# First attention chunk of a macaron layer: tile loads, two tiles normalised by VectorE, a PSUM bank for each half's transposes, scores' low part last

## The chip, the cores and the metric

One NeuronCore of a Trainium2 chip runs the whole program as one launch; the other cores are idle. The metric is the device time of one execution in microseconds (us). The engines are TensorE (PE; its weight loads are listed apart as PEld), VectorE (DVE), ScalarE (ACT), GpSimd (POOL), and SyncE (SP), which issues most of the transfers. They run their own instruction streams and wait for each other only on semaphores.

## The reference

The input is 8 x 512 tokens of 256 numbers. Three blocks follow each other:

```
x = x + 0.5 * moe(layernorm(x))      # 8 experts, top 2, capacity 1.25, gelu(a) * g
x = x + attn(layernorm(x))           # parameter attention
x = x + 0.5 * moe(layernorm(x))

attn(u):  s = u @ key.T              # key: 1024 x 256
          g = gelu(s)
          w = g / norm(g) * sqrt(1024)
          return w @ value           # value: 1024 x 256
```

Everything is float32. The kernel keeps that precision by splitting the operands of its large products into a high and a low part: a product is then high x high + high x low + low x high (`PRODUCTS`, line 55).

## The kernel before

The 4096 tokens are 32 tiles of 128 (`T`), and four tiles are a chunk (`CT`, 8 chunks, `CH`). In the first expert block the sums of x and the experts' results are kept in a tensor in device memory, `token_sums`: GpSimd gathers rows of it, VectorE adds a result, and GpSimd scatters them back. When the last of these stores has landed, SP loads the sums back to the tensor `x` in SBUF, chunk by chunk (lines 269 and 270, 512 KB each, one semaphore `x_back[c]` for each chunk), and then issues the loads of the first weights of the next expert block (line 271).

Attention then runs over the chunks. Before the scores of a chunk can start, its input has to be normalised, transposed and split:

- VectorE takes statistics of each tile (`back_stats`, which calls `norm_stats`, line 890) and forms mean and variance (`norm_var`, lines 892 to 897); GpSimd raises the variance to the power -0.5 and forms the shift (`power_a`, lines 316 and 323).
- ScalarE applies scale and shift to the four tiles (`norm_a`, line 752, which calls `norm_apply`, line 742) and writes `xn`.
- TensorE transposes the chunk in two halves of 128 columns (`lna_transposes`, line 652, four transposes each), both into the same PSUM bank, `TP` (bank 6). The second half may therefore start only when the first half has been read out.
- ScalarE copies a half to the high part of `aT` (`lna_hi`, line 830), then VectorE subtracts it from the bank to get the low part (`lna_lo`, line 1137), which also frees the bank (`axT_ready`). `aT` and the ring of gelu results live in the tensor `w_hl`, so the rows of the trace name that tensor.

The scores of one step (`scores`, line 660) are six matmuls: for each of the three products the two halves. A chunk has eight such steps of 128 keys. For the first step of a chunk TensorE waits for both low parts (line 663).

For the chunks after the first, these steps are written into the running loop of the chunk before (lines 696 to 725 on TensorE, with the same order on the other engines), so that they lie beside its matmuls. For the first chunk there is nothing to lie beside: the calls stand ahead of the loop, in lines 692 to 695 on TensorE, 834 to 836 on ScalarE, 1154 to 1156 on VectorE and 486 and 487 on GpSimd. The order on each engine is the one in which the program is written; nothing reorders it. On VectorE, the statistics of chunk 1 are taken in the first two steps of the loop, behind the low part of the gelu (lines 1163 to 1169).

Of the kernel before, what the change touches and what calls it, by code (L numbers as in the profile page):

```python
# [57 lines left out]
def macaron_kernel(nc, x_in, key_in, val_in, wg_in, w_in, w_out, out):  # L58
# [15 lines left out]
    with ExitStack() as ctx:  # L74
# [110 lines left out]
        gate_loaded = [sem(f"gate_loaded{q}") for q in range(4)]  # L185
        x_back = [sem(f"x_back{c}") for c in range(CH)]
        sums_stored = sem("sums_stored")
        sum_loaded = [sem(f"sum_loaded{b}") for b in range(2)]
# [14 lines left out]
        def xnT_of(r):  # L203

            return act[:, 0:KT, :] if r < CH and r % 2 else xnT

        def xn_slot(r):
# [11 lines left out]
        def _(sp):  # L219
# [47 lines left out]
            for b in range(2):  # L267
                sp.wait_ge(slot_stored[b], 32 * (LAYER_CHUNKS // 2) + 32)
            for c in range(CH):
                sp.dma_start(x[:, CT * c:CT * (c + 1), :], sums_v[0][c]).then_inc(x_back[c], 16)  # L270
# [243 lines left out]
        def _(pe):  # L514
# [137 lines left out]
            def lna_transposes(c, kt, free):  # L652
                if kt == 0:
                    pe.wait_ge(lna_ready, c + 1)
                pe.wait_ge(*free)
                for t in range(CT):
                    mm = nc.tensor.transpose(TP[:, t * P:(t + 1) * P], xn[:, c % 2, t, kt * P:(kt + 1) * P], ident[:])
                mm.then_inc(atp_done, 1)

            def scores(n):  # L660
                c, st = divmod(n, ST)
                if st == 0:
                    pe.wait_ge(axT_ready, KT * (c + 1))
                if n >= 2:
                    pe.wait_ge(agelu_done, n - 1)
                for m, (a, b) in enumerate(PRODUCTS):
                    for kt in range(KT):
                        mm = nc.tensor.matmul(bank[n % 2][:], keyT[:, a, kt, st * P:(st + 1) * P], aT[:, c % 2, b, kt, :],  # L668
                                              start=(m == 0 and kt == 0), stop=(m == 2 and kt == KT - 1))
                mm.then_inc(scores_done, 1)  # L670
# [20 lines left out]

            tp_free = (xT_ready, LAYER_CHUNKS)
            for kt in range(KT):
                lna_transposes(0, kt, tp_free)
                tp_free = (axT_ready, kt + 1)
            for c in range(CH + 3):
# [35 lines left out]
        def _(act_e):  # L732
# [5 lines left out]

            def norm_apply(kind, chunk, slot, ready):

                for t in range(CT):
                    ins = nc.scalar.activation(xn[:, slot, t, 0:D], x[:, CT * chunk + t, :], ACT.Identity,  # L742
                                               bias=shift[:, kind, t:t + 1], scale=rstd[:, kind, t:t + 1])
# [11 lines left out]
            def norm_a(c):  # L755

                act_e.wait_ge(rstda_ready, c + 1)
                if c >= 2:
                    act_e.wait_ge(atp_done, KT * (c - 1))
                norm_apply(0, c, c % 2, lna_ready)  # L760

# [68 lines left out]
            def lna_hi(c, kt):  # L830
                act_e.wait_ge(atp_done, KT * c + kt + 1)
                nc.scalar.copy(aT[:, c % 2, HI, kt, :], TP[:]).then_inc(axT_hi, 1)

# [46 lines left out]
        def _(dve):  # L880
# [219 lines left out]
            def back_stats(c, ts):  # L1100
                dve.wait_ge(x_back[c], 16)
                for t in ts:
                    ins = norm_stats(0, CT * c + t)
                return ins
# [32 lines left out]
            def lna_lo(c, kt):  # L1137
                dve.wait_ge(axT_hi, KT * c + kt + 1)
                nc.vector.tensor_tensor(aT[:, c % 2, LO, kt, :], TP[:], aT[:, c % 2, HI, kt, :].bitcast(F32),  # L1139
                                        ALU.subtract).then_inc(axT_ready, 1)  # L1140
# [12 lines left out]

            norm_var_a(0, back_stats(0, range(CT)))
            for kt in range(KT):
                lna_lo(0, kt)
# [65 lines left out]
```

## Time and profile before

| what | value |
|---|---|
| time, median of 3 executions | 1157.88 us (1157.46 to 1163.14) |
| the profiled execution's own time | 1157.6 us |
| its span, first to last instruction | 1155.8 us |
| TensorE busy, matmuls | 1027.0 us, 89% |
| TensorE busy, weight loads | 991.0 us, 86% |
| VectorE busy | 793.4 us, 69% |
| GpSimd busy | 693.1 us, 60% |
| ScalarE busy | 418.0 us, 36% |

The span is 1.8 us shorter than the execution's own time; this rest lies around it. Busy time of TensorE is from the first matmul's start to a modelled end, so a busy engine may still be one that works at its lower clock. In the page's strip of 40 slices TensorE is near its full share in most slices and low in four places: at the start, where the first routing is worked out, around 490 to 510 us, between the first expert block and attention, and around 765 to 775 us, ahead of the second expert block.

### The profile page before, as it was taken

Reading aid. Unit: us, or ns where it says so; the run is one execution under the profiler, and the core shown is the slowest. Engines: PE = TensorE matmul, PEld = TensorE weight load, DVE = VectorE, ACT = ScalarE, POOL = GpSimd, SP = SyncE. Lnnn points to the kernel's source line nnn. Section 1 sums busy time; section 2 is a strip of 40 time slices with the busy share of each in tenths; the row PEclk is TensorE's granted clock in tenths of the full one; section 3 lists DMA queues with packets and bytes.
Section 4 is the critical chain, followed back from the end, with each engine's and each line's share of the span. In section 5 each row is a group of like instructions: output and inputs, shape, how many; then the busy total and the mean of one; then the engine's idle time right before and its main releaser. Section 6 shows DMA issues by size and latency. Waiting matters only on the chain.

```text
span 1155.8 us, 22617 instructions
## 1 busy us (share of the span) xinstructions
PE 1027.0 (89%) x7922; PEld 991.0 (86%) x7922; DVE 793.4 (69%) x2382; ACT 418.0 (36%) x844; POOL 693.1 (60%) x728
## 2 busy tenths in 40 slices
PE   4754999999899999859999999449999999999996
PEld 3653999999899999849899999339999999999996
DVE  4987777777577776625566665577676776777764
ACT  3532322222222232147777776323222232222221
POOL 3435667667666677515454454457676776676764
PEclk9955999999999999969999999659999999999998
DMA  9522343332333322160111111123333324422320
GB/s 327 176 63 84 61 127 95 118 124 73 118 89 113 128 79 79 57 200 20 37 38 37 38 37 41 52 91 56 125 99 118 95 77 132 140 78 87 89 63 9
DMA packets 68543, 106.10 MB, mean 92 GB/s; under 512 B 20836, under 2 KB 51560, under 8 KB 68400
## 3 DMA queue, kind: packets, MB, share of 16 engines
q0 software_dynamic: 23680, 56.62, 16.5%
q1 hardware_dynamic: 44784, 48.44, 13.3%
q8 instruction: 48, 0.79, 0.3%
q14 instruction: 31, 0.25, 0.1%
HBM read 81.98 MB, written 37.95 MB: 104 GB/s over the span
## 4 chain that ended last, share of the span: by engine, by line
PE 65%; issue 8%; POOL 5%; DMA 5%; DVE 5%; ACT 1%; POOLq 0%; DVEq 0%; SPq 0%
PE bank L585 31%; PE bank L598 16%; PE bank L668 7%; PE bank L679 6%; PE bank L567 2%; DMA io<-token_sums,cur_out 2%; DMA token_sums<-io,cur_out 1%; POOL token_sums L395 1%; POOL io L386 1%; POOL rows L370 1%; PE bank L530 1%; POOL oh_code L340 1%; DVE io L1077 1%; DMA normed_tokens<-half_gate 1%; POOL w_hl L348 1%
## 5 line engine op out<-in xcount | busy, mean ns | idle before, releaser
L585 PE MATMUL bank<-xT,w_hl 128*128 128x256 f32 x3840 | 523.9, 286 | 4.9 <-DVE xT L1029 2.8
L585 PEld LDWEIGHTS bank<-xT,w_hl 128*128 128x128 f32 x3840 | 487.4, 193 | 5.9 <-DVE xT L1029 3.6
L787 ACT ACTIVATE act<-bank 128x256 f32<-128x256 f32 x320 | 122.9, 384 | 542.8 <-PE bank L585 541.3
L598 PE MATMUL bank<-w_hl,m_ring 128*128 128x256 f32 x1920 | 284.0, 284 | 11.4 <-DVE m_ring L1062 10.7
L598 PEld LDWEIGHTS bank<-w_hl,m_ring 128*128 128x128 f32 x1920 | 252.9, 192 | 14.7 <-DVE m_ring L1062 13.3
L1058 DVE TENSOR_TENSOR act<-act,bank 128x256 f32<-128x256 f32 x320 | 133.6, 418 | 126.4 <-ACT act L787 126.2
L370 POOL DMA_INDIRECT rows<-normed_tokens,cur_in x160 | 160.7, 1005 | 71.4 <-issue 33.3
L1062 DVE TENSOR_TENSOR m_ring<-act,m_ring 128x256 fp32r<-128x256 f32 x320 | 137.5, 430 | 10.9
L497 POOL TENSOR_TENSOR sqsum<-sqsum,sq 128x512 f32<-128x512 f32 x56 | 72.6, 1296 | 92.0 <-ACT sq L857 91.8
L386 POOL DMA_INDIRECT io<-token_sums,cur_out x80 | 84.3, 1054 | 49.0 <-DMA token_sums<-io,cur_out 26.2
L386 POOL DMA_INDIRECT io<-out_x,cur_out x80 | 84.3, 1054 | 46.9 <-DMA out_x<-io,cur_out 23.8
L1077 DVE SCALAR_TENSOR_TENSOR io<-bank,slot_gate,io 128x256 f32<-128x256 f32 x160 | 69.6, 476 | 58.6 <-DMA io<-token_sums,cur_out 25.0
L1060 DVE CAST m_ring<-act 128x256 fp32r<-128x256 f32 x320 | 100.9, 315 | 11.0
L395 POOL DMA_INDIRECT token_sums<-io,cur_out x80 | 85.7, 1071 | 35.0 <-issue 23.2
L1164 DVE TENSOR_TENSOR w_hl<-act,w_hl 128x512 fp32r<-128x512 f32 x64 | 48.7, 761 | 82.0 <-ACT w_hl L848 82.0
L395 POOL DMA_INDIRECT out_x<-io,cur_out x80 | 83.9, 1048 | 35.0 <-issue 22.3
L679 PEld LDWEIGHTS bank<-val,w_hl 128*128 128x128 f32 x768 | 100.2, 190 | 5.0
L668 PE MATMUL bank<-w_hl,keyT 128*128 128x512 f32 x384 | 103.0, 405 | 1.4 <-DVE w_hl L1139 1.4
L679 PE MATMUL bank<-val,w_hl 128*128 128x256 f32 x768 | 101.9, 283 | 0.0
L668 PEld LDWEIGHTS bank<-w_hl,keyT 128*128 128x128 f32 x384 | 69.3, 193 | 13.8 <-DVE w_hl L1139 1.8
L316 POOL TENSOR_TENSOR rstd<-var,neg_half 128x4 f32<-128x4 f32 x32 | 33.3, 1041 | 56.2 <-DVE var L897 52.8
L742 ACT ACTIVATE xn<-x,shift,rstd 128x256 f32<-128x256 f32 x96 | 49.8, 590 | 37.1 <-POOL shift L323 37.1
(131 smaller groups left out, 1029.7 us busy)
## 6 DMA issues: line engine op xcount, KB each, us to landing
w_raw<-in_L_ffn_W_in SPq DMA_DIRECT2D x16, 1024.0 KB, 5.4
normed_tokens<-xn SPq DMA_DIRECT2D x16, 516.0 KB, 4.0
w_raw<-in_L_ffn_W_out SPq DMA_DIRECT2D x16, 512.0 KB, 7.0
x<-in_L_attn_inputs SPq DMA_DIRECT2D x8, 512.0 KB, 7.8
x<-token_sums SPq DMA_DIRECT2D x8, 512.0 KB, 7.5
out_x<-x SPq DMA_DIRECT2D x8, 512.0 KB, 2.9
rows<-normed_tokens,cur_in POOLq DMA_INDIRECT x160, 3.7
io<-token_sums,cur_out POOLq DMA_INDIRECT x80
```

Of the source, the lines that this page charges most:

```text
L370: nc.gpsimd.indirect_dma_start(out=slot_in[q % IN_BUFS][:, s, :], out_offset=None, in_=xnorm, in_offset=bass.IndirectOffsetOnAxis(ap=cur_i ...
L386: nc.gpsimd.indirect_dma_start(out=sum_rows[q % 2][:, s, :], out_offset=None, in_=sums[layer], in_offset=bass.IndirectOffsetOnAxis(ap=cur_ ...
L395: nc.gpsimd.indirect_dma_start(out=sums[layer], out_offset=bass.IndirectOffsetOnAxis(ap=cur_out[:, q // CPE, n:n + 1], axis=0), in_=sum_ro ...
L585: mm = nc.tensor.matmul(bank[s % 4][:, half * SW:(half + 1) * SW], w_in_hl[:, (q // CPE) % 2, a, kt, f0:f0 + P], xT[:, q % 2, c, kt, 0:SW] ...
L598: mm = nc.tensor.matmul(bank[4 + q % 2][:, sl * D:(sl + 1) * D], m_ring[:, s % 4, a, sl * P:(sl + 1) * P], w_out_hl[:, q // CPE, c, ft, :] ...
L668: mm = nc.tensor.matmul(bank[n % 2][:], keyT[:, a, kt, st * P:(st + 1) * P], aT[:, c % 2, b, kt, :], start=(m == 0 and kt == 0), stop=(m = ...
L679: mm = nc.tensor.matmul(bank[2 + 2 * (c % 2) + t // 2][:, (t % 2) * D:(t % 2 + 1) * D], ring[:, n % RING, a, t * P:(t + 1) * P], val[:, b, ...
L787: nc.scalar.activation(m_act[:, s % 4, :], bank[s % 4][:, 0:SW], ACT.Gelu).then_inc(gelu_done, 1)
L1058: nc.vector.tensor_tensor(h, h, bank[s % 4][:, SW:2 * SW], ALU.mult).then_inc(hid_done, 1)
L1060: nc.vector.tensor_copy(m_ring[:, s % 4, HI, :], h).then_inc(hid_hi, 1)
L1062: nc.vector.tensor_tensor(m_ring[:, s % 4, LO, :], h, m_ring[:, s % 4, HI, :].bitcast(F32), ALU.subtract).then_inc(hid_ready, 1)
L1077: ins = nc.vector.scalar_tensor_tensor(sum_rows[q % 2][:, sl, :], bank[4 + q % 2][:, sl * D:(sl + 1) * D], slot_gate[:, q % 2, sl:sl + 1], ...
```

## The change

Five edits, all for the first attention chunk; the others keep their code.

1. SP loads chunk 0 of `x` by four transfers of one tile (128 KB), each with a semaphore of its own, in place of one of 512 KB; VectorE waits for a tile ahead of that tile's statistics.
2. ScalarE normalises tiles 0 and 1; VectorE waits for scale and shift and normalises tiles 2 and 3 with a `tensor_scalar`. TensorE waits for both.
3. The transposes of the second half go to bank 4, so they wait for no read-out of the first half.
4. The first step of scores waits for the two high parts only, and its order of products is changed, so that the two matmuls with the low part of `aT` come last; TensorE waits for the low parts ahead of these.
5. `lna_hi` and `lna_lo` read the bank that belongs to the half.

```diff
--- before.py
+++ after.py
@@ -184,6 +184,8 @@
         gate_masked, gate_picked = sem("gate_masked"), sem("gate_picked")
         gate_loaded = [sem(f"gate_loaded{q}") for q in range(4)]
         x_back = [sem(f"x_back{c}") for c in range(CH)]
+        x_back_tile = [sem(f"x_back_tile{t}") for t in range(CT)]
+        lna_dve = sem("lna_dve")
         sums_stored = sem("sums_stored")
         sum_loaded = [sem(f"sum_loaded{b}") for b in range(2)]
         keyT_psum, keyT_hi, keyT_ready, val_ready = sem("keyT_psum"), sem("keyT_hi"), sem("keyT_ready"), sem("val_ready")
@@ -204,6 +206,10 @@
 
             return act[:, 0:KT, :] if r < CH and r % 2 else xnT
 
+        def lna_bank(c, kt):
+
+            return bank[4] if c == 0 and kt == 1 else TP
+
         def xn_slot(r):
 
             return r % XN if r < CH else 2 + r % 2
@@ -266,7 +272,9 @@
             sp.wait_ge(w_split, E * PIECES)
             for b in range(2):
                 sp.wait_ge(slot_stored[b], 32 * (LAYER_CHUNKS // 2) + 32)
-            for c in range(CH):
+            for t in range(CT):
+                sp.dma_start(x[:, t, :], sums_v[0][0][:, t, :]).then_inc(x_back_tile[t], 16)
+            for c in range(1, CH):
                 sp.dma_start(x[:, CT * c:CT * (c + 1), :], sums_v[0][c]).then_inc(x_back[c], 16)
             load_weights(0)
             for c in range(CH):
@@ -652,18 +660,25 @@
             def lna_transposes(c, kt, free):
                 if kt == 0:
                     pe.wait_ge(lna_ready, c + 1)
-                pe.wait_ge(*free)
+                if kt == 0 and c == 0:
+                    pe.wait_ge(lna_dve, 1)
+                if free:
+                    pe.wait_ge(*free)
                 for t in range(CT):
-                    mm = nc.tensor.transpose(TP[:, t * P:(t + 1) * P], xn[:, c % 2, t, kt * P:(kt + 1) * P], ident[:])
+                    mm = nc.tensor.transpose(lna_bank(c, kt)[:, t * P:(t + 1) * P], xn[:, c % 2, t, kt * P:(kt + 1) * P], ident[:])
                 mm.then_inc(atp_done, 1)
 
             def scores(n):
                 c, st = divmod(n, ST)
-                if st == 0:
+                if n == 0:
+                    pe.wait_ge(axT_hi, KT)
+                elif st == 0:
                     pe.wait_ge(axT_ready, KT * (c + 1))
                 if n >= 2:
                     pe.wait_ge(agelu_done, n - 1)
-                for m, (a, b) in enumerate(PRODUCTS):
+                for m, (a, b) in enumerate(PRODUCTS if n else (PRODUCTS[0], PRODUCTS[2], PRODUCTS[1])):
+                    if n == 0 and m == 2:
+                        pe.wait_ge(axT_ready, KT)
                     for kt in range(KT):
                         mm = nc.tensor.matmul(bank[n % 2][:], keyT[:, a, kt, st * P:(st + 1) * P], aT[:, c % 2, b, kt, :],
                                               start=(m == 0 and kt == 0), stop=(m == 2 and kt == KT - 1))
@@ -689,10 +704,9 @@
                                           start=True, stop=True)
                 mm.then_inc(sumsq_done, 1)
 
-            tp_free = (xT_ready, LAYER_CHUNKS)
-            for kt in range(KT):
-                lna_transposes(0, kt, tp_free)
-                tp_free = (axT_ready, kt + 1)
+            lna_transposes(0, 0, (xT_ready, LAYER_CHUNKS))
+            lna_transposes(0, 1, None)
+            tp_free = (axT_ready, KT)
             for c in range(CH + 3):
                 for st in range(ST):
                     n = c * ST + st
@@ -736,9 +750,9 @@
                     act_e.wait_ge(logits_done, r - 1 if r < CH else r)
                 nc.scalar.copy(xnT_of(r)[:, kt, :], TP[:]).then_inc(xnT_ready, 1)
 
-            def norm_apply(kind, chunk, slot, ready):
-
-                for t in range(CT):
+            def norm_apply(kind, chunk, slot, ready, tiles=range(CT)):
+
+                for t in tiles:
                     ins = nc.scalar.activation(xn[:, slot, t, 0:D], x[:, CT * chunk + t, :], ACT.Identity,
                                                bias=shift[:, kind, t:t + 1], scale=rstd[:, kind, t:t + 1])
                 ins.then_inc(ready, 1)
@@ -757,7 +771,7 @@
                 act_e.wait_ge(rstda_ready, c + 1)
                 if c >= 2:
                     act_e.wait_ge(atp_done, KT * (c - 1))
-                norm_apply(0, c, c % 2, lna_ready)
+                norm_apply(0, c, c % 2, lna_ready, range(CT) if c else range(2))
 
             def gate_exps(layer):
                 act_e.wait_ge(exp_in, layer + 1)
@@ -829,7 +843,7 @@
 
             def lna_hi(c, kt):
                 act_e.wait_ge(atp_done, KT * c + kt + 1)
-                nc.scalar.copy(aT[:, c % 2, HI, kt, :], TP[:]).then_inc(axT_hi, 1)
+                nc.scalar.copy(aT[:, c % 2, HI, kt, :], lna_bank(c, kt)[:]).then_inc(axT_hi, 1)
 
             norm_a(0)
             for kt in range(KT):
@@ -1098,8 +1112,11 @@
                     back(NPAIR - 1, s)
 
             def back_stats(c, ts):
-                dve.wait_ge(x_back[c], 16)
+                if c:
+                    dve.wait_ge(x_back[c], 16)
                 for t in ts:
+                    if c == 0:
+                        dve.wait_ge(x_back_tile[t], 16)
                     ins = norm_stats(0, CT * c + t)
                 return ins
 
@@ -1136,7 +1153,7 @@
 
             def lna_lo(c, kt):
                 dve.wait_ge(axT_hi, KT * c + kt + 1)
-                nc.vector.tensor_tensor(aT[:, c % 2, LO, kt, :], TP[:], aT[:, c % 2, HI, kt, :].bitcast(F32),
+                nc.vector.tensor_tensor(aT[:, c % 2, LO, kt, :], lna_bank(c, kt)[:], aT[:, c % 2, HI, kt, :].bitcast(F32),
                                         ALU.subtract).then_inc(axT_ready, 1)
 
             def norm_var_a(c, ins):
@@ -1152,6 +1169,10 @@
                     x[:, CT * c + t, :], ALU.mult, ALU.add)
 
             norm_var_a(0, back_stats(0, range(CT)))
+            dve.wait_ge(rstda_ready, 1)
+            for t in range(2, CT):
+                ins = nc.vector.tensor_scalar(xn[:, 0, t, 0:D], x[:, t, :], rstd[:, 0, t:t + 1], shift[:, 0, t:t + 1], ALU.mult, ALU.add)
+            ins.then_inc(lna_dve, 1)
             for kt in range(KT):
                 lna_lo(0, kt)
```

## Rows read from the trace of the kernel before

**Rows 1.** Cores: span and mean granted clock of TensorE.
```profile
core 0: 1155.8 us, clock 0.940
```

**Rows 2.** Windows: stretch; busy PE, PEld, DVE, ACT, POOL; clock; DMA share, GB/s.
```profile
480.00:500.00 20.00, 6.46 (x52) 6.06 (x51) 7.53 (x25) 1.31 (x4) 7.45 (x8) 0.76 0.40 130
500.00:510.00 10.00, 5.46 (x16) 4.00 (x17) 1.38 (x2) 3.12 (x7) 0.00 (x0) 0.50 1.05 356
600.00:700.00 100.00, 99.12 (x680) 90.52 (x679) 67.20 (x242) 73.47 (x134) 47.10 (x46) 1.00 0.13 43
```

**Rows 3.** Chain that ended last, 492 to 512 us: start, length, what.
```profile
492.18 3.85 DMA x<-token_sums
...
496.06 1.42 DVE stats L890 x4
...
498.24 1.06 POOL rstd L316
...
499.61 2.08 ACT xn L742 x4
...
501.73 1.13 PE bank L657 x4
...
502.88 0.59 ACT w_hl L832
...
503.50 0.70 DVE w_hl L1139
...
506.76 4.91 PE bank L668 x12
```

**Rows 4.** Line 270's first two issues: duration min/median/max in ns; issue to landing.
```profile
L270 SPq DMA_DIRECT2D x<-token_sums x2: 372/437/502, 492.2 to 492.6; - x2
DMA to landing us min/median/max: 3.9/4.5/5.1
```

**Rows 5.** Timeline of SP: the fourth and fifth issue of line 270.
```profile
493.70 1.27 SPq L270 DMA_DIRECT2D x<-token_sums  x2
```

**Rows 6.** Line 249, 32 KB transfers: duration in ns; issue to landing.
```profile
L249 SPq DMA_DIRECT2D token_gates<-half_gate x2: 332/332/332, 108.7 to 772.6; - x2
DMA to landing us min/median/max: 1.4/1.4/1.5
```

**Rows 7.** Tile x: durations in ns, min/median/max, of all statistics and normalisations.
```profile
L890 DVE BATCH_NORM_STATS2 stats<-x x96: 401/410/431, 5.0 to 730.7; 128x6 f32<-128x256 f32 x96
L742 ACT ACTIVATE xn<-x,shift,rstd x96: 584/588/605, 8.6 to 734.7; 128x256 f32<-128x256 f32 x96
```

**Rows 8.** Timeline: statistics of two tiles of chunk 1 on VectorE.
```profile
511.62 0.75 DVE L890 BATCH_NORM_STATS2 stats<-x 128x6 f32<-128x256 f32 x2
```

**Rows 9.** Groups by line on VectorE, 128x256 float32: busy us, mean ns, idle.
```profile
L1060 DVE CAST m_ring<-act 128x256 fp32r<-128x256 f32 x320 | 100.9, 315 | 11.0
L1150 DVE SCALAR_TENSOR_TENSOR x<-bank,rstd,x 128x256 f32<-128x256 f32 x32 | 13.2, 476 | 1.1 <-POOL rstd L316 1.1
```

**Rows 10.** Line 657, 500 to 507 us: durations in ns of the transposes.
```profile
L657 PE MATMUL bank<-ident,xn x8: 417/421/473, 501.7 to 504.9; 128*128 128x128 f32 x8
```

**Rows 11.** Chain, one step of scores in the running loop.
```profile
519.59 1.47 PE bank L668 x6
```

**Rows 12.** Windows in which the granted clock rises.
```profile
510.50:511.00 0.50, 0.50 (x3) 0.39 (x2) 0.00 (x0) 0.50 (x2) 0.00 (x0) 0.68 0.07 25
114.50:115.00 0.50, 0.50 (x4) 0.50 (x4) 0.00 (x0) 0.00 (x0) 0.50 (x1) 0.63 1.05 384
780.00:780.50 0.50, 0.50 (x4) 0.50 (x4) 0.00 (x0) 0.00 (x0) 0.20 (x2) 0.53 0.69 266
```

**Rows 13.** Timeline of PE: where unbroken work begins, first expert block.
```profile
109.84 2.93 PE L585 MATMUL bank<-xT,w_hl 128*128 128x256 f32 x12 [1.40 <-DVE xT L1029]
```

**Rows 14.** Chain: where unbroken work begins, second expert block.
```profile
775.03 2.93 PE bank L585 x12
```

**Rows 15.** TensorE's waits, 500 to 760 us: us in total, times, longest.
```profile
PE bank L657 <- ACT xn L742: 15.1, 2, 14.8
```

## The prediction, made before the changed kernel ran

> **What bounds the kernel now.** I read the span and clock first [rows 1]: 1155.8 us on one core, inside an execution of 1157.6 us, and a mean granted clock of 0.940, so the clock is low somewhere. The strip of slices sends the eye to the stretch around 490 to 510 us, and the windows show what it is [rows 2]: from 480 to 500 us TensorE is busy for 6.46 of 20 us, from 500 to 510 us for 5.46 of 10 at half clock (1.2 GHz), while at 600 to 700 us it is busy for 99.12 of 100 at full clock. Before the stretch the first expert block has ended, after it attention runs with TensorE as its bound. Between them only latency counts, one engine after the other. So I followed the chain of waits through it [rows 3]. The reader sees a relay: SP's load of chunk 0 (492.18, 3.85 us), four statistics (1.42), mean and variance, the power on GpSimd (1.06), four normalisations on ScalarE (2.08), transposes of one half (1.13), the high part (0.59), the low part (0.70), then the last three once more for the second half, which are not shown, and at 506.76 the first scores. Two steps of scores, twelve matmuls, take 4.91 us there.
>
> The change touches four links of this relay. What it takes out is taken from the end of the program one for one, as long as what follows depends on the scores and not on something else; that is checked below.
>
> **Loads by tiles (edit 1).** What goes is the statistics of three tiles, if those of tiles 0 to 2 are done when tile 3 lands. Four take 1.42 us in the relay [rows 3], one 0.41 [rows 7]: 1.42 - 0.41 = 1.01 us. When does tile 3 land? SP issues four transfers where it issued one. The first four issues of line 270 start at 492.18, 492.6, about 493.2 and 493.70 [rows 3 to 5], so the fourth tile would be issued 1.52 us after the first. Chunk 0 lands 3.85 us after its issue, at 496.03, chunk 1 is issued at 492.6 and lands 5.1 us later, at 497.7 [rows 4]: 512 KB take 1.7 us once they flow, 128 KB 0.42, and 3.85 - 1.7 = 2.15 us lie around the flow. A tile issued at 493.70 then lands at 493.70 + 2.15 + 0.42 = 496.27, 0.24 late. If a small transfer issues at the 0.33 us of the 32 KB ones [rows 6], the fourth goes at 493.2 and lands at 495.8, 0.2 early. I take no shift, landing at 496.03. The ends: the fastest transfer shown lands in 1.4 us [rows 6], 493.7 + 1.4 = 495.1 (0.9 us gained); a tile that takes as long as the whole chunk did lands at 493.70 + 3.85 = 497.55 (1.5 us lost).
>
> What is queued behind the three extra issues: the loads of chunks 1 to 7 and the two of weights, some 1.5 us later each. Chunk 1 would land at about 499.2; its statistics begin at 511.62 [rows 8] and will begin near 507. There are 8 us to spare, so this costs nothing. The waits for each tile on VectorE have nothing of use behind them.
>
> The Trainium skill speaks against this edit: "DMA: Bandwidth & Descriptors", sections "Anatomy of one DMA" and "Bandwidth", gives a transfer a fixed part of about 2.0 us whatever its size and asks for batches of 1 MiB or more. An estimate from its 2.0 us and 436 GB/s: four tiles in a row take 9.2 us where one load of 512 KB takes 3.2, 6.0 later, and the time would be 1159.7. This trace has 3.85 us for the one load, and it shows loads that overlap: the second chunk lands 1.7 us after the first. What the rule would make of this kernel by its rows is the third rival below.
>
> **Two tiles on VectorE (edit 2).** ScalarE's four normalisations take 2.08 us in the relay, one takes 0.588 [rows 3, 7], so they follow each other every (2.08 - 0.588) / 3 = 0.497 us and two take 1.085. Gain 2.08 - 1.085 = 0.99 us, if VectorE is no later with its two. It starts at the same moment, since scale and shift release both. No row shows a `tensor_scalar` of 128x256 with scale and shift by partition; the nearest are a copy of that shape at 315 ns and a multiply-add with a scale by partition, out of PSUM, at 476 ns [rows 9]. Two take 0.63 to 0.95 us, within the 1.085. Without that cover (over 0.54 us each) it would cost what lies above 1.085. VectorE's new wait for scale and shift has `lna_lo` of the first half behind it, which can't start before the transposes anyway. TensorE's second wait costs one more release, some 0.02 to 0.04 us as between any two links.
>
> **A bank for each half, low part last (edits 3 to 5).** Before, from the first transpose to the first scores, 506.76 - 501.73 = 5.03 us [rows 3]. After: eight transposes in a row. Four took 1.13 us, one 0.42 [rows 10], so one follows the other every 0.237 us and eight take 7 x 0.237 + 0.42 = 2.08. The high part of the first half (0.59) lies beside the second four. Then the second high part, with the steps between links: 2.08 + 0.02 + 0.59 + 0.04 = 2.73 us. Gain 5.03 - 2.73 = 2.30. The low part of the second half ends 0.03 + 0.70 = 0.73 us after the high part; what hides it is the first four matmuls of the scores. Even at the pace of the running loop, six in 1.47 us [rows 11], four take 0.98; at half clock about double. So its cover is at least 0.25 us. If it were gone, it would cost at most 0.73.
>
> **The clock.** TensorE works at 1.2 GHz when the scores begin and rises at 510.82 (a mean of 0.68 in half a microsecond, 36% of it at full clock), 4.06 us after the unbroken work began at 506.76 [rows 3, 12]. The other two rises come 114.87 - 109.84 = 5.0 and 780.47 - 775.03 = 5.4 us after unbroken work began [rows 12 to 14]. The mean of the three is 4.84; a rise later by 0.78 us costs half of that, 0.39, since the work in between runs at half pace. I put 0.39 into the sum; the ends are 0 and 0.7 lost on this count, and a gain if the transposes count as a beginning (second rival).
>
> **What follows.** Chunk 1's normalisation was 14.8 and 0.3 us of TensorE's waits for `xn`: the 0.3 is chunk 1's [rows 15]. Its chain starts from the low part of the first gelu, thus from the scores, and moves with them. From there TensorE is the bound, and no later event hangs on a moment that doesn't move, as the weights for the second expert block are issued right behind these loads and split only at the end of attention (lines 271 and 866). So the gain stays.
>
> **Sum.** 1.01 + 0 + 0.99 + 2.30 - 0.39 = 3.91 us off the profiled execution's own 1157.6: 1153.7 us. That execution is 0.3 us below the median of the runs shown, 1157.88, which is less than the terms are known to. A half per cent, 5.8 us, is about what a measurement of this kernel can tell from no change; the gain is 0.34%.
>
> **Rivals.**
> First, late tiles: each of the four transfers takes the whole chunk's 3.85 us and tile 3 lands at 497.55. For it: nothing shows a read of 128 KB alone. Against it: the flow of 512 KB is 1.7 us of the 3.85. Gain 3.91 - 1.5 = 2.4, time 1155.2.
> Second, early clock: the eight transposes and the scores lie so close that the clock rises 4.06 us after the first transpose. Transposes begin 2.0 us earlier than before, at 499.7, scores at 502.4, the rise at 503.8, 1.4 us after the scores begin in place of 4.06: (4.06 - 1.4) / 2 = 1.3 gained in place of 0.39 lost. Time 1152.0. Against it: in the trace the transposes that begin at 501.73 brought no rise at 505.8.
> Third, the other side: tile loads land one after another, each waiting for the landing of the one before. Price: each 2.15 + 0.42 = 2.6 us, so the fourth lands at 492.18 + 10.3 = 502.5, 6.4 us late, and the rest gives 3.9: 2.5 us slower, 1160.1. It decides from a landing of tile 3 at about 499.9. With the 3.85 us of a whole chunk for each it would be 1165.1. Against it: the second chunk's landing 1.7 us after the first.
> Fourth, the gain is given back: something after the relay holds a moment of its own and attention ends where it did, 1157.6. For it: the second routing has waits of many engines; against it: all of them start from work that moves.
>
> **How the numbers follow.** The forecast has 0.72, with 1152.5 to 1155.0 from its own terms. Late tiles have 0.10, early clock 0.10, loads in a row 0.04, given back 0.04. The range leaves out 1 in 10 on either side at most: 1151.5 to 1157.0, which takes in the late tiles and the early clock. Faster by over 0.5% means below 1152.1: half of the early clock and a little of the forecast, where transfers land at their early end, 0.12. Slower by over 0.5%, above 1163.7, needs loads in a row at their long end: 0.04. The rest, 0.84, is within 0.5%.
>
> **What would show it.** Right: tile 3's statistics start at about 3.85 us after the first issue, and one of them stands between landing and variance; two normalisations on ScalarE of 1.09 us with two on VectorE inside them; eight transposes in about 2.1 us, scores some 2.7 us after the first of them; no idle time of TensorE between the fourth and fifth matmul of the scores; 14 us of idle TensorE shortened by 2.0. Wrong: a statistic that waits for a tile over 0.3 us past 496.1, VectorE's second tile behind ScalarE's, a wait of TensorE for the low part, or a new idle gap ahead of chunk 1's transposes larger than 0.3 us. The prediction as a whole is wrong if attention's start moves by less than 3 us or the time doesn't follow it.

## The result, and the profile after

The changed kernel takes 1154.99 us (median of 20 executions, 1149.91 to 1158.86); the kernel before takes 1159.24 us beside it (20 executions, 1156.50 to 1164.12). The ratio is 0.9963, with a 95% interval of 0.9949 to 0.9977: 4.25 us less, 0.37%. A second series of the changed kernel, 12 executions against 28, gave 0.998 (0.9964 to 0.9996).

The profiled executions hide this. The one before took 1157.6 us (span 1155.8), the one after 1157.04 (span 1155.3), half a microsecond less. Where the gain is, and where that one execution lost most of it again, is seen when the spans are cut at marks that both have. The cuts are the first matmul of the first expert block, SP's first issue for chunk 0, the first matmul of the scores, the first matmul of the second expert block and the end, each a start in the timeline:

| stage, us | before | after | after, second trace | after, third trace |
|---|---|---|---|---|
| first expert block, up to SP's first issue | 382.34 | 383.84 | 383.52 | 382.37 |
| relay: SP's first issue to the scores | 14.58 | 10.29 | 10.18 | 10.19 |
| attention and second routing | 268.27 | 268.32 | 268.74 | 268.50 |
| second expert block | 380.77 | 382.98 | 380.48 | 380.28 |

The relay is 4.3 to 4.4 us shorter in every trace, and attention keeps its length. The 3.7 us that the first trace of after lost stand in the two expert blocks, whose code is the same; the two other traces don't have most of them. What made the blocks longer in that one execution is not shown.

The chain of waits of the changed kernel through the same stretch (start, length, what), as the answer to [rows 3]:

```profile
494.58 2.64 DMA x<-token_sums
...
497.25 0.83 DVE stats L904 x2
...
498.84 1.06 POOL rstd L324
...
500.21 1.10 ACT xn L756 x2
...
501.35 1.98 PE bank L668 x8
...
503.36 0.59 ACT w_hl L846
...
504.00 4.97 PE bank L683 x12
```

This is the same relay with three links gone: two statistics in place of four, two normalisations on ScalarE in 1.10 us in place of 2.08, and one set of eight transposes, one high part and no low part ahead of the scores, in place of two rounds. From the first transpose to the scores it is 504.00 - 501.35 = 2.65 us, before 5.03.

What lies beside the chain stands in the timeline of all engines (start, length, engine, line, tiles, count, and in brackets the idle time before and what ended it):

```profile
493.71 1.77 SPq L276 DMA_DIRECT2D x<-token_sums  x4
...
495.82 0.43 DVE L904 BATCH_NORM_STATS2 stats<-x 128x6 f32<-128x256 f32 x1 [6.44 <-DMA x<-token_sums]
496.42 0.43 DVE L904 BATCH_NORM_STATS2 stats<-x 128x6 f32<-128x256 f32 x1 [0.17 <-DMA x<-token_sums]
497.25 0.82 DVE L904 BATCH_NORM_STATS2 stats<-x 128x6 f32<-128x256 f32 x2 [0.41 <-DMA x<-token_sums]
...
500.21 1.09 ACT L756 ACTIVATE xn<-x,shift,rstd 128x256 f32<-128x256 f32 x2 [14.05 <-POOL shift L331]
500.21 0.74 DVE L1174 TENSOR_SCALAR xn<-x,rstd,shift 128x256 f32<-128x256 f32 x2 [1.46 <-POOL shift L331]
...
503.98 0.69 DVE L1156 TENSOR_TENSOR w_hl<-bank,w_hl 128x512 fp32r<-128x512 f32 x1 [0.16 <-ACT w_hl L846]
```

The four tile loads are issued within 1.77 us. The statistics of tiles 0 and 1 begin as these land, those of tiles 2 and 3 run as a pair from 497.25: tile 3 is there by the time VectorE is done with tile 2. VectorE's two normalisations (0.74 us) start with ScalarE's two and end 0.35 us sooner. The last low part runs from 503.98, beside the first matmuls of the scores.

The loads themselves, from the rows of line 276, first the issues at 493.71 and 494.11, then the fourth, which starts at 495.05 (duration of the issue in ns, min/median/max; issue to landing in us):

```profile
L276 SPq DMA_DIRECT2D x<-token_sums x2: 344/384/425, 493.7 to 494.1; - x2
...
DMA to landing us min/median/max: 2.1/2.2/2.3
```

```profile
L276 SPq DMA_DIRECT2D x<-token_sums x1: 433/433/433, 495.0 to 495.0; - x1
...
DMA to landing us min/median/max: 2.6/2.6/2.6
```

A tile lands 2.1 to 2.6 us after its own issue, where a chunk took 3.9 [rows 4]. But it is issued later: the fourth tile lands at 495.05 + 2.6 = 497.65, 3.94 us after the first issue, where the one load of 512 KB took 3.85 [rows 3]. In the two other traces of after it is 3.8.

The clock, in the window where it rises (columns as in [rows 12]):

```profile
508.00:508.50 0.50, 0.50 (x3) 0.45 (x2) 0.26 (x1) 0.50 (x2) 0.00 (x0) 0.82 1.10 410
```

64% of this half microsecond are at 2.4 GHz, so the rise is at 508.18, 4.18 us after the scores begin; before it was 4.06.

### The profile page after: what moved, and what is told of

It is laid out like the page before. It is cut to its first block, busy times and chain, and to the rows that moved or that the text cites. A ratio compares the mean times of both kernels' runs of the same rounds, so it can differ in the third digit from the quotient of the medians.

```text
span 1155.3 us, 22620 instructions
## 1 busy us (share of the span) xinstructions
PE 1029.2 (89%) x7922; PEld 993.8 (86%) x7922; DVE 795.7 (69%) x2384; ACT 417.0 (36%) x842; POOL 694.5 (60%) x728
## 4 chain that ended last, share of the span: by engine, by line
PE 71%; issue 9%; DVE 8%; POOL 6%; DMA 3%; ACT 2%; POOLq 0%; SPq 0%; DVEq 0%
PE bank L593 35%; PE bank L606 18%; PE bank L683 7%; PE bank L694 5%; PE bank L575 3%; POOL oh_code L348 2%; POOL w_hl L356 1%; PE bank L538 1%; DVE stats L904 1%; POOL token_sums L403 1%; DMA token_sums<-io,cur_out 1%; PE bank L530 1%; DMA io<-token_sums,cur_out 1%; DVE io L1091 1%; ACT xn L756 1%
## 5 line engine op out<-in xcount | busy, mean ns | idle before, releaser
L575 PE MATMUL bank<-ident,rows 128*128 128x128 f32 x320 | 50.3, 281 | 12.9 <-DMA rows<-normed_tokens,cur_in 6.7
```

What stands on the lines that cost most here:

```text
L575: mm = nc.tensor.transpose(TP[:, kt * SW + s * P:kt * SW + (s + 1) * P], slot_in[q % IN_BUFS][:, s, kt * P:(kt + 1) * P], ident[:])
```

## The experiments

All the traces are read by the relay, from SP's first issue of chunk 0 to the first matmul of the scores, since a whole execution scatters by several microseconds. The single executions of edits 1, 2, 3 with 5, and 4 took 1156.69, 1161.21, 1156.71 and 1161.42 us, with one of before at 1154.80 beside them, and so tell nothing by themselves.

**Edit 1 alone.** In the kernel before:

```diff
-            for c in range(CH):
+            for t in range(CT):
+                sp.dma_start(x[:, t, :], sums_v[0][0][:, t, :]).then_inc(x_back_tile[t], 16)
+            for c in range(1, CH):
                 sp.dma_start(x[:, CT * c:CT * (c + 1), :], sums_v[0][c]).then_inc(x_back[c], 16)
```

Expected: 

> Edit 1 alone, in the kernel before. Measured by the relay, from SP's first issue of chunk 0 to the first matmul of the scores: 14.58 us before, 10.29 with all edits. Theory (links add up, tiles land at the pace of their issues): the last tile lands 3.9 us after the first issue, as the whole chunk did; statistics end 4.4 us after it in place of 5.30; relay 13.65. Rival (tile loads wait for one another's landing): last tile at 8 us or more, relay over 17. Rival (the gain of all edits is made by the banks alone): relay 14.6.

The timeline:

```profile
492.98 1.77 SPq L271 DMA_DIRECT2D x<-token_sums  x4
...
496.00 0.99 DVE L893 BATCH_NORM_STATS2 stats<-x 128x6 f32<-128x256 f32 x2 [0.16 <-DMA x<-token_sums]
...
506.29 7.86 PE L671 MATMUL bank<-w_hl,keyT 128*128 128x512 f32 x24 [1.40 <-DVE w_hl L1145]
```

Relay 506.29 - 492.98 = 13.31 us, 1.27 less than before. The last pair of statistics ends 4.01 us after the first issue; in the three traces of the changed kernel it is 4.25 to 4.37. The tiles land a little sooner or later from execution to execution: the fourth takes 2.2 us here, 2.5 to 2.6 there. That accounts for most of the 0.34 us by which the relay beats what was expected. The theory holds, and neither rival does.

**Edit 2 alone.** In the kernel before:

```diff
-                norm_apply(0, c, c % 2, lna_ready)
+                norm_apply(0, c, c % 2, lna_ready, range(CT) if c else range(2))
...
+            dve.wait_ge(rstda_ready, 1)
+            for t in range(2, CT):
+                ins = nc.vector.tensor_scalar(xn[:, 0, t, 0:D], x[:, t, :], rstd[:, 0, t:t + 1], shift[:, 0, t:t + 1], ALU.mult, ALU.add)
```

Expected: 

> Edit 2 alone, in the kernel before. Theory (links add up): two normalisations on ScalarE of 1.10 us with VectorE's two (0.74 us together) beside them, relay 14.58 - 0.98 = 13.6. Rival (VectorE's share or the second wait of TensorE shows): VectorE's two end behind ScalarE's, relay over 13.8.

The timeline:

```profile
496.29 7.04 SPq L271 DMA_DIRECT2D x<-token_sums  x8
...
503.77 1.09 ACT L745 ACTIVATE xn<-x,shift,rstd 128x256 f32<-128x256 f32 x2 [15.18 <-POOL shift L324]
503.77 0.74 DVE L1160 TENSOR_SCALAR xn<-x,rstd,shift 128x256 f32<-128x256 f32 x2 [1.46 <-POOL shift L324]
...
509.95 8.37 PE L671 MATMUL bank<-w_hl,keyT 128*128 128x512 f32 x24 [1.40 <-DVE w_hl L1142]
```

Relay 13.66 us, 0.92 less. The two engines start together, and VectorE ends first.

**Edits 3 and 5 alone.** In the kernel before:

```diff
-            for kt in range(KT):
-                lna_transposes(0, kt, tp_free)
-                tp_free = (axT_ready, kt + 1)
+            lna_transposes(0, 0, (xT_ready, LAYER_CHUNKS))
+            lna_transposes(0, 1, None)
+            tp_free = (axT_ready, KT)
```

Expected: 

> Edits 3 and 5 alone, in the kernel before: the second half's transposes in bank 4, scores with their old order and wait. Theory (links add up): eight transposes in 1.98 us, then high and low part of the second half, 1.98 + 0.02 + 0.59 + 0.03 + 0.69 + 0.04 = 3.35 from the first transpose to the scores in place of 5.03; relay 12.9. Rival (the two banks do the whole of what edits 3 to 5 do, 2.38): relay 12.2.

The timeline:

```profile
493.24 7.58 SPq L274 DMA_DIRECT2D x<-token_sums  x8
...
502.81 1.97 PE L662 MATMUL bank<-ident,xn 128*128 128x128 f32 x8 [14.82 <-ACT xn L746]
...
506.18 7.61 PE L673 MATMUL bank<-w_hl,keyT 128*128 128x512 f32 x24 [1.40 <-DVE w_hl L1143]
```

Relay 12.94 us, 1.64 less; from the first transpose to the scores 3.37 in place of 5.03.

**Edit 4 alone.** In the kernel before:

```diff
-                if st == 0:
+                if n == 0:
+                    pe.wait_ge(axT_hi, KT)
+                elif st == 0:
                     pe.wait_ge(axT_ready, KT * (c + 1))
...
+                    if n == 0 and m == 2:
+                        pe.wait_ge(axT_ready, KT)
```

Expected: 

> Edit 4 alone, in the kernel before: one bank, low part of the first step of scores last. Theory (links add up): the scores no longer wait for the second low part, 0.03 + 0.69 us, relay 13.86, and TensorE has no idle time ahead of the fifth matmul of the scores. Rival (low part not hidden): idle time of TensorE ahead of the fifth matmul, and two steps of scores longer than 4.9 us by it.

The timeline:

```profile
496.84 7.07 SPq L270 DMA_DIRECT2D x<-token_sums  x8
...
506.52 1.12 PE L657 MATMUL bank<-ident,xn 128*128 128x128 f32 x4 [14.91 <-ACT xn L746]
...
510.83 7.89 PE L672 MATMUL bank<-w_hl,keyT 128*128 128x512 f32 x24 [0.68 <-ACT w_hl L836]
```

Relay 13.99 us, 0.59 less; from the first transpose to the scores 4.31, 0.72 less than 5.03. The other 0.13 us is a load and its statistics that were that much slower in this execution (first issue to the end of the statistics 5.41 us, before 5.30). The row of the scores shows no break: its 24 matmuls run without idle time between them.

The four parts alone save 1.27 + 0.92 + 1.64 + 0.59 = 4.42 us; together they save 4.29 to 4.40. They add up, as links of one chain should, as closely as single traces can tell: the load of 512 KB alone took 3.85 to 4.0 us in before and in the three runs that keep it.

**Tiles in a row.** In the changed kernel, the prediction's third rival made real:

```diff
             for t in range(CT):
+                if t:
+                    sp.wait_ge(x_back_tile[t - 1], 16)
                 sp.dma_start(x[:, t, :], sums_v[0][0][:, t, :]).then_inc(x_back_tile[t], 16)
```

Expected: 

> The changed kernel, but SP waits for the landing of each tile of chunk 0 ahead of the next tile's issue: the third rival of the prediction, made on purpose. A tile alone lands 2.1 us after its issue in the changed kernel's trace. Theory (overlapping loads are what makes edit 1 free): four times 2.1 plus a step each, last tile some 8.6 us after the first issue in place of 3.94; relay from the first issue to the first scores 10.29 + 8.6 + 0.4 - 3.94 - 0.4 = 14.9, thus worse than before's 14.58. Rival (loads were in a row anyway): relay stays near 10.3.

The chain of waits:

```profile
489.82 1.98 DMA x<-token_sums
...
491.82 2.06 DMA x<-token_sums
...
493.90 1.90 DMA x<-token_sums
...
495.81 2.00 DMA x<-token_sums
...
504.19 5.50 PE bank L685 x12
```

Each tile takes 1.9 to 2.06 us from issue to landing when it is alone. Relay 504.19 - 489.82 = 14.37 us: 4.1 to 4.2 worse than with overlap, nearly the whole gain of the change. The expectation was half a microsecond too long and had the sign against the kernel before wrong: it is 0.2 better, not 0.3 worse.

**Two queues.** In the changed kernel SP issues tiles 0 and 2, ScalarE's queue tiles 1 and 3:

```diff
-            for t in range(CT):
+            for t in range(0, CT, 2):
                 sp.dma_start(x[:, t, :], sums_v[0][0][:, t, :]).then_inc(x_back_tile[t], 16)
...
+            for b in range(2):
+                act_e.wait_ge(slot_stored[b], 32 * (LAYER_CHUNKS // 2) + 32)
+            for t in range(1, CT, 2):
+                act_e.dma_start(x[:, t, :], sums_v[0][0][:, t, :]).then_inc(x_back_tile[t], 16)
             norm_a(0)
```

Expected: 

> The changed kernel, but tiles 1 and 3 of chunk 0 are issued by ScalarE's queue, which is idle there, tiles 0 and 2 by SP. Theory (the pace of the issues, 0.45 us each, sets when the last tile lands): last issue 0.45 us after the first, last tile some 2.8 us after it in place of 3.94, then VectorE's statistics are the bound; relay 9.5 to 9.7 in place of 10.29. Rival (the flow of the data or the memory sets it): last tile at 3.9 us, relay 10.3.

The timeline:

```profile
491.89 0.82 SPq L276 DMA_DIRECT2D x<-token_sums  x2
491.89 0.85 ACTq L851 DMA_DIRECT2D x<-token_sums  x2
...
494.39 1.53 DVE L908 BATCH_NORM_STATS2 stats<-x 128x6 f32<-128x256 f32 x4 [6.83 <-DMA x<-token_sums]
...
501.86 8.27 PE L683 MATMUL bank<-w_hl,keyT 128*128 128x512 f32 x24 [0.67 <-ACT w_hl L846]
```

Relay 9.97 us, 0.2 to 0.3 better than the changed kernel, not the 0.6 to 0.8 expected. All four issues are out within 0.85 us, but now a tile lands 2.5 to 3.0 us after its issue in place of 1.9 to 2.6. So both theories were too simple: with two queues the last issue is earlier, but the first landing comes later (2.5 us in place of 1.9 to 2.1), and then VectorE's four statistics, 1.53 us almost without a gap, set the end.

**A busy gap.** In the changed kernel TensorE runs matmuls that nobody reads, between its last expert matmul and the transposes:

```diff
+            pe.wait_ge(result_added, LAYER_CHUNKS + 2)
+            for _ in range(48):
+                nc.tensor.matmul(bank[5][:], keyT[:, HI, 0, 0:P], keyT[:, HI, 0, 0:CW], start=True, stop=True)
             lna_transposes(0, 0, (xT_ready, LAYER_CHUNKS))
```

Expected: 

> The changed kernel with 48 matmuls of 128x512 on keyT into bank 5, which nobody reads, between the end of the first expert block and the transposes: TensorE doesn't stand still for 13 us. Theory (the clock's price in this stretch is real): granted clock 1.0 through transposes and scores; eight transposes in 1.1 us in place of 1.98, the first two steps of scores in 2.9 to 3.5 us in place of 4.97; chunk 1's transposes 2.2 to 3.0 us earlier after the last landing of the stores. Rival (from the scores on ScalarE and VectorE set the pace): the transposes' 0.9 us are gained, but chunk 1's transposes come only about 0.9 us earlier.

The timeline:

```profile
486.08 11.18 PE L709 MATMUL bank<-keyT 128*128 128x512 f32 x48 [0.97 <-DVE io L1094]
...
490.36 1.77 SPq L276 DMA_DIRECT2D x<-token_sums  x4
...
497.99 1.09 PE L668 MATMUL bank<-ident,xn 128*128 128x128 f32 x8 [0.72 <-ACT xn L759]
...
499.81 5.77 PE L683 MATMUL bank<-w_hl,keyT 128*128 128x512 f32 x24 [0.73 <-ACT w_hl L849]
...
510.41 0.66 PE L668 MATMUL bank<-ident,xn 128*128 128x128 f32 x4 [0.58 <-ACT xn L759]
```

The theory's local numbers came: eight transposes 1.09 us in place of 1.97, 24 matmuls of the scores 5.77 in place of 7.69, and chunk 1's transposes 20.05 us after SP's first issue in place of 22.45 to 22.86. From SP's first issue to the second expert block it is 276.10 us, in the changed kernel 278.6 to 278.9: 2.5 to 2.8 are gained and kept that far. But the execution took 1160.88 us, because the second expert block took 392.64 us, some 10 to 12 more than in the other traces.

**The changed kernel again.** Nothing edited.

Expected: 

> The changed kernel once more, for the spread between executions. Theory: the relay repeats within 0.2 us (10.29), while the two expert blocks, whose code the change doesn't touch, differ from the first trace by a microsecond or two. Rival (the change makes the expert blocks slower): both are again 1.5 and 2.2 us longer than in the trace of before.

Relay 10.18, first block 383.52, second block 380.48 us: the first as expected, and of the two extra lengths the second is gone. The whole execution took 1154.17 us. This is the second trace of the table above.

**A busy gap with two queues** (46 matmuls), timed.

Expected: 

> The changed kernel with two queues for chunk 0's tiles and 46 idle matmuls that keep TensorE at work through the gap. Theory (latency before the scores and the clock behind them pass to the end one for one): relay 10.2 - 0.25 - 0.8 = 9.2 us, and from SP's first issue to the second expert block 276.0 us (before 282.9, the changed kernel 278.6 and 278.9); time 2.5 to 3 us below the changed kernel, ratio to before 0.993 to 0.995. Rival (matmuls in the gap cost clock later, in the second expert block): that block again over 390 us and the time not below the changed kernel's.

Relay 9.17 and 275.99 us to the second block, as the theory has it; but that block took 386.68 us, so the forecast of the time missed: the ratio to before is 0.9995 (0.998 to 1.0011).

**A busy gap, timed.** The kernel with 48 matmuls again.

Expected: 

> The changed kernel with 48 idle matmuls, again and timed. In its first execution the second expert block took 392.6 us, 10 to 12 more than in the nine other traces. Theory (that is the spread of single executions): the block takes 380 to 383 us here, time 2 to 3 us below the changed kernel, ratio to before 0.993 to 0.996. Rival (the idle matmuls cost clock later): again over 390 us, and the median no better than before's.

Second block 391.21 us, median 1160.25, ratio 1.0018 (0.9996 to 1.0041): the theory of a chance execution fell. The timeline of TensorE shows where the time goes. Each expert block has a hardware loop of three turns, thus two back edges, the jumps from the end of its code to the start. Here is the first back edge of the second block, in the first trace of this kernel:

```profile
869.51 2.69 PE L593 MATMUL bank<-xT,w_hl 128*128 128x256 f32 x11 [2.45 <-issue]
873.06 0.37 PE L593 MATMUL bank<-xT,w_hl 128*128 128x256 f32 x1 [0.86 <-issue]
```

TensorE waits 2.45 and 0.86 us at 869.5 and 873 for nothing that the trace releases, and then works at 1.2 GHz until about 876. The next back edge, at 965.78, has 1.77 and 1.70 us. The kernel with two queues and 46 matmuls has such waits at the same two places, 4.13 and 2.47 us in all; there the granted clock stayed at 1.00 from 868 to 880 us, behind the first of them, and its block lost about half as much. No trace of a kernel without a busy gap has such a wait at a back edge of this block. What differs is in the page's part on transfers (queue, kind: packets, MB, share), first the changed kernel, then this one:

```profile
q8 instruction: 48, 0.79, 0.3%
```

```profile
q8 instruction: 66, 1.08, 0.4%
```

Queue 8 carries code. 0.79 MB in 48 are 16 KB a piece, and the kernel with 48 more matmuls, thus 96 more instructions (each has a weight load), fetches 18 pieces more, 9 for each back edge that waits. In the Trainium skill, "Runtime: NRT & Kernel Launch", section "Instruction fetch mechanics", an engine's code memory is refilled in blocks of 16 KiB, 256 instructions, and a taken branch to code that is not there has to wait for it; the trace agrees in the size of a piece and in the waits at the back edges, though not every back edge waits.

The first expert block has such waits too, in every trace, that of before included (2.15 and 0.61 us at 306 us). So the busy gap is not needed for them. Which of its two back edges wait, one or both, differs between executions of the same code. The second trace of the changed kernel, for one, waits at both and fetches nine pieces more; this is its second:

```profile
q8 instruction: 57, 0.93, 0.3%
```

```profile
307.52 1.66 PE L593 MATMUL bank<-xT,w_hl 128*128 128x256 f32 x12 [2.00 <-issue]
310.49 0.97 PE L606 MATMUL bank<-w_hl,m_ring 128*128 128x256 f32 x6 [1.30 <-issue]
```

Over all fourteen traces the count goes with the back edges that wait: 48 or 49 pieces with one, 57 with two (five of the six runs between edit 1 alone and two queues have this as well), 66 with three.

**The changed kernel, timed.**

Expected: 

> The changed kernel beside the two others on the same chip. Theory: ratio to before 0.995 to 0.998, relay 10.2 to 10.3 us. Rival (the gain doesn't repeat): ratio 1.0 within its interval.

Ratio 0.998 (0.9964 to 0.9996), relay 10.19 us: the theory's. This is the third trace.

**A busy gap in 256 instructions.** The idea that follows from the pieces: let TensorE's program grow by a whole piece.

```diff
+            pe.wait_ge(result_added, LAYER_CHUNKS + 2)
+            idle_cols = oh_hi[:].rearrange("p m t n -> p (m t n)")[:, 0:160]
+            for _ in range(128):
+                nc.tensor.matmul(bank[5][:, 0:160], ones[:], idle_cols, start=True, stop=True)
             lna_transposes(0, 0, (xT_ready, LAYER_CHUNKS))
```

Expected: 

> The changed kernel with the gap filled by 128 short matmuls (128x160, bfloat16) in place of 48 long ones: TensorE's program grows by 256 instructions in place of 96, and the instruction queue moves 16 KB at a time, thus 256 instructions of 64 bytes (0.79 MB in 48). Theory (96 more instructions shift the second expert block's loop against these pieces, so that its back edges wait for code: 66 pieces in place of 48, and two waits of 3.3 us that nothing in the trace releases; 256 shift it by a whole piece): 48 to 52 pieces, no such wait in the second expert block, which takes 380 to 383 us; relay 9.3 to 9.5, from SP's first issue to the second expert block 276.0 us; ratio to before 0.992 to 0.995. Rival (filling the gap with matmuls costs the second block time, or any more code does): the block over 386 us again, 66 pieces or more, ratio 1.0.

The code queue, and the timeline:

```profile
q8 instruction: 49, 0.80, 0.3%
```

```profile
488.89 9.03 PE L710 MATMUL bank<-oh_hi,ones 128*128 128x160 bf16 x128 [0.97 <-DVE io L1095]
...
500.54 1.75 PE L668 MATMUL bank<-ident,xn 128*128 128x128 f32 x8 [2.62 <-ACT xn L760]
...
502.97 7.91 PE L683 MATMUL bank<-w_hl,keyT 128*128 128x512 f32 x24 [0.68 <-ACT w_hl L850]
```

49 pieces, no such wait in the second block, 380.14 us: with more instructions than the kernel that lost 10 us, it loses none. So neither matmuls in the gap as such nor the amount of code costs the block its time. It fits that the place of the code decides, but that is not shown: the matmuls were of another kind and shorter too, and the first block waits at one back edge or at two with the same code. The gain in the relay was missed: the 128 matmuls were shorter than I took them for, ended at 488.89 + 9.03 = 497.92, and TensorE stood for 2.62 us before the transposes. The window in which the clock falls:

```profile
500.00:501.00 1.00, 0.46 (x3) 0.46 (x4) 0.13 (x1) 0.49 (x1) 0.00 (x0) 0.91 1.05 353
```

It falls around 500.8, 2.9 us after the matmuls ended, and the scores run at 1.2 GHz as in the changed kernel: relay 9.80, chunk 1's transposes 22.23 us after SP's first issue, 278.39 to the second block. Ratio to before 0.9968 (0.995 to 0.9986), the changed kernel's within the intervals. A version that has both, the full gap and the whole piece, follows from these two and wasn't run. Thus no version here is shown to beat the changed kernel.

## Where the prediction was right, and where not

The time was forecast at 1153.7 us with a gain of 3.9; measured are 1154.99 and 4.25. The range holds it, and "within 0.5%" came true.

- **Bound.** Latency ahead of attention, a relay through all engines: right. A gain in the relay of 4.3 us arrives as 3.9 to 4.2 us at the second expert block (282.85 before, 278.61 to 278.92 after).
- **Statistics.** Forecast 1.01 us, measured 5.30 - 4.37 = 0.93 in the first trace of after, 1.05 in the second. The landing of tile 3 held to 0.1 us: 3.85 after the first issue was put down, 3.8 to 3.94 came. The picture behind it is right in the second trace, where VectorE waits 0.29 us for tile 3 and takes its statistic alone. In the first and the third, VectorE waits for tile 2, and two statistics follow in a row, since tiles 2 and 3 land 0.4 us apart. The 2.15 + 0.42 = 2.57 us from issue to landing fit the fourth tile of an overlapping four (2.5 to 2.6), but not a tile alone, which takes 1.9 to 2.06; that bears on the third rival.
- **Two tiles on VectorE.** Forecast 0.99, measured 0.98. The unseen `tensor_scalar` takes 0.74 us for two, inside the bounds of 0.63 and 0.95.
- **Banks and low part.** Forecast 2.30, measured 2.38: eight transposes take 1.98, not 2.08. No idle time ahead of the fifth matmul.
- **Clock.** 0.39 was put down for a rise 4.84 us after the scores begin. In the first trace of after it came at 4.18 us and cost 0.06. Over the kernels without a busy gap it came 3.98 to 5.63 us after; the mean of ten traces (before, the changed kernel three times, the four single edits, the tiles in a row and the two queues) is 4.72. The mean was about right, but the term is no effect of the change: it corrects the one execution that the sum starts from, whose rise was early. Without it the terms add up to 4.30, and the relay gave 4.29 to 4.40. This may be why the gain in time, 4.25, came out above the forecast 3.91, but its interval of 2.7 to 5.9 us is too wide to tell. Nor did the rise come by the second rival, 4.06 us after the first transpose: 505.4 passed without one.
- **Rivals.** Late tiles: no, a tile doesn't take a chunk's 3.85 us. Loads in a row: not so, and its price was wrong. With 2.0 us for a tile, loads in a row cost 4.1 us, nearly the gain, and no more; the forecast of 2.5 us slower came from the 2.57 a tile. The rule of the Trainium skill that stood beside it ("DMA: Bandwidth & Descriptors", section "Anatomy of one DMA") gives some 2.0 us and the bytes at 436 GB/s, measured on GpSimd's path; an estimate by it is 2.3 us for a tile, and SP's tile alone took 1.9 to 2.06, 0.2 to 0.4 less. That these times add up had to be forced by waits on SP. Given back: no.
- **The reference point.** The step that missed is the last one, the base. The sum was made against one execution of 1157.6 us, held to be 0.3 below the median of three; the median of 20 is 1159.24, so that execution was 1.6 below. The difference between forecast and measured time, 1.3 us, is that, less the 0.34 by which the gain was larger. The two errors cancel in part, which is luck. The three executions shown lay between 1157.46 and 1163.14, so a single one was no firm base.

## What to carry to other kernels

Where one stage hands over to the next and nothing overlaps, follow the chain of waits and add up its links: each link shortened was worth its own microseconds here, four of them 0.6 to 1.6 each, and the sum arrived at the end. Measure such a change between two marks in the trace, not by whole times, as executions of the same code scattered by 9 us. And when a local gain doesn't arrive, look at the loops behind it: instructions added ahead of a loop can cost more there than they save here.

## What the runs showed of the hardware

- A read of 128 KB landed 1.9 to 2.06 us after its issue when it was alone, 512 KB after 3.85 to 4.0 us. SP issued a tile every 0.40 to 0.47 us, so that the last of four tiles landed 3.5 to 3.94 us after the first issue, hardly sooner than one large load. What the four gave is an earlier first tile, after 1.9 to 2.1 us.
- TensorE's code came in pieces of 16 KB. Nine pieces, and 2.4 to 4.1 us in two waits shortly behind one another, belong to one back edge that waits, in all fourteen traces. With 92 or 96 instructions more ahead of the second block's loop both of its back edges waited, in three of three traces; with 256 more, and in the ten traces with none of these, neither did. In the first block one or both waited. In the traces of the changed kernel the count is 48, 57 and 48, so part of the scatter between executions of the same code is of this kind; what decides it there was not tested.
- In a gap filled with 48 matmuls the granted clock was 1.00 through 11 us without other work for TensorE (486 to 497 us). In the run whose shorter matmuls ended 2.62 us before the transposes, it fell to 1.2 GHz around 500.8.
